# Row maxima of the attention scores as pairs of 64-row products

## The diff under test

The maxima's products use 64 rows and the high terms alone. The twelve are ordered as six pairs of equal width. The first of a pair takes its rows from QQ and KK (the head's own half), the second from a new stack QD, which holds the same high term of q in the other half, and the other half of KK. A pair is issued together, one product in each of the two PSUM banks, and waits for both reductions of the pair before.

```diff
@@ -802,9 +802,11 @@
 CHUNKS = [(Q, j, max(j * P, Q * 512), (Q + 1) * 512 - max(j * P, Q * 512)) for Q in range(2) for j in range(4 * Q + 4)]
 NC = len(CHUNKS)
 
-MAXES = [(i, k0, min((i + 1) * P - k0, 512)) for i in range(QT) for k0 in range(0, (i + 1) * P, 512)]
+MAXES = [(0, 0, 128), (4, 512, 128), (1, 0, 256), (5, 512, 256), (2, 0, 384), (6, 512, 384),
+         (3, 0, 512), (4, 0, 512), (5, 0, 512), (6, 0, 512), (7, 0, 512), (7, 512, 512)]
+assert sorted(MAXES) == [(i, k0, min((i + 1) * P - k0, 512)) for i in range(QT) for k0 in range(0, (i + 1) * P, 512)]
 assert len(MAXES) == NC
-MAX_AT = [2, 2, 1, 2, 1, 2, 1, 1, 0, 0, 0, 0]
+MAX_AT = [2, 2, 0, 2, 0, 2, 2, 2, 0, 0, 0, 0]
 assert sum(MAX_AT) == NC
 LAG = 4
 RF = 4
@@ -867,6 +869,7 @@
 
         QQ = [[sb(f"QQ{g}{s}", [P, T], FP16) for s in range(2)] for g in range(2)]
         KK = [[sb(f"KK{g}{s}", [P, T], FP16) for s in range(2)] for g in range(2)]
+        QD = [sb(f"QD{g}", [P, T], FP16) for g in range(2)]
         QM = [sb(f"QM{s}", [P, T], FP16) for s in range(2)]
         KM = [sb(f"KM{s}", [P, T], FP16) for s in range(2)]
         mx = sb("mx", [P, 2, QT])
@@ -1004,7 +1007,10 @@
 
             def build_qk(n, g):
 
-
+                sp.wait_ge(high_done, 4 * n + 2)
+                for s in range(2):
+                    own, other = halves_of(s)
+                    sp.dma_start(QD[g][other, :], QH[own, :]).then_inc(qk_stack[s], 16)
                 for operand, sources in ((QQ, (QH, QL)), (KK, (KH, KH))):
                     sp.wait_ge(low_done, 4 * n + (2 if operand is QQ else 4))
                     for s in range(2):
@@ -1122,7 +1128,7 @@
             act.wait_ge(proj_ps, 4 * n + part + 1)
             if part == 0:
                 for s in range(2):
-                    wait(act, qk_stack[s], 64 * n)
+                    wait(act, qk_stack[s], 80 * n)
                     wait(act, qm_stack[s], 32 * n)
             dst = (QH, KH)[part // 2]
             act.activation(dst[:, part % 2 * 512:(part % 2 + 1) * 512], ps_proj[part % 2], ACT.Copy,
@@ -1194,14 +1200,17 @@
             split_product(pe, ps_proj[part % 2], wqk_h[:, part // 2, :], wqk_l[:, part // 2, :],
                           high[:, bass.ds(col, 512)], low[:, bass.ds(col, 512)]).then_inc(proj_ps, 1)
 
-        def max_chunk(pe, n, g, s, t):
-            i, k0, cols = MAXES[t]
+        def max_pair(pe, n, g, s, t):
+
             k = NC * (2 * n + s) + t
+            own, other = (slice(0, HS), slice(HS, P)) if s == 0 else (slice(HS, P), slice(0, HS))
             if t == 0:
-                pe.wait_ge(qk_stack[s], 64 * n + 64)
-            wait(pe, mx_done, k - 1)
-            pe.matmul(ps_mx[t % 2][:, 0:cols], QQ[g][s][:, i * P:(i + 1) * P], KK[g][s][:, k0:k0 + cols],
-                      start=True, stop=True).then_inc(mx_ps, 1)
+                pe.wait_ge(qk_stack[s], 80 * n + 80)
+            wait(pe, mx_done, k)
+            for u, (operand, rows) in enumerate(((QQ[g][s], own), (QD[g], other))):
+                i, k0, cols = MAXES[t + u]
+                pe.matmul(ps_mx[u][:, 0:cols], operand[rows, i * P:(i + 1) * P], KK[g][s][rows, k0:k0 + cols],
+                          start=True, stop=True).then_inc(mx_ps, 1)
 
         def turn_max(pe, n, s):
             pe.wait_ge(mpair_done, 2 * n + s + 1)
@@ -1279,9 +1288,9 @@
             for t in range(NC):
                 scores(pe, n, g, s, t)
                 if not (last and s == 1):
-                    for _ in range(MAX_AT[t]):
-                        max_chunk(pe, nn, ng, ns, mt)
-                        mt += 1
+                    if MAX_AT[t]:
+                        max_pair(pe, nn, ng, ns, mt)
+                        mt += MAX_AT[t]
                 if t >= LAG:
                     values(pe, n, s, t - LAG)
                 elif s == 1:
@@ -1319,8 +1328,8 @@
                 wait(pe, vl_done, v - 3)
                 ts, cs = slice(v // 2 * P, (v // 2 + 1) * P), slice(v % 2 * 512, (v % 2 + 1) * 512)
                 split_product(pe, ps_v[v % 4][:, :], latT_h[:, ts], latT_l[:, ts], wv_h[:, cs], wv_l[:, cs]).then_inc(v_ps, 1)
-                if v in FIRST_MAX_AT:
-                    max_chunk(pe, 0, 0, 0, FIRST_MAX_AT.index(v))
+                if v in FIRST_MAX_AT and FIRST_MAX_AT.index(v) % 2 == 0:
+                    max_pair(pe, 0, 0, 0, FIRST_MAX_AT.index(v))
             turn_max(pe, 0, 0)
             pe.wait_ge(vl_done, 2 * NT)
             pe.wait_ge(ones_done, 1)
```

## The program it belongs to

```python
q = (x @ w_q).reshape(Bx, Tx, N_HEAD, HEAD_SIZE)
att = jnp.einsum('bqhd,bkhd->bhqk', q, k) * HEAD_SIZE ** -0.5
att = jnp.where(causal, att, -jnp.inf)
att = jax.nn.softmax(att, axis=-1)
y = jnp.einsum('bhqk,bkhd->bqhd', att, v)
```

## Baseline

| | |
|---|---|
| median of three runs | 928.24 us (927.75 to 928.64) |
| the profiled execution, its span | 929.13 us, 927.4 us |
| busy over the span: TensorE, ScalarE, VectorE, GpSimd | 767.2, 679.3, 657.6, 563.3 us |
| busy in 500:640 us (140 us): the same | 128.84, 130.08, 102.70, 102.10 us |
| granted TensorE clock in 300:640 us | 1.00 |
| row-maximum products, all | 384, 110.9 us busy, 330 ns each |
| 512-column reductions without a mask, all | 128, 87.6 us busy, 684 ns each |
| ScalarE's exponentials waiting for scores in 400:640 us | 9.6 + 6.3 us |

### One profiled run, no edit

How to read it: one execution, slowest core, us unless ns; L and a number is a source line. 1 busy time by engine, 2 the same in 40 slices (tenths; PEclk the granted TensorE clock), 3 DMA queues, 4 the chain that set the end, 5 groups by cost and what they waited for, 6 DMA issues and landing times. The chain is left out here.

```text
span 927.4 us, 25839 instructions
## 1 busy us (share of the span) xinstructions
PE 767.2 (83%) x7194; PEld 555.4 (60%) x7225; DVE 657.6 (71%) x2001; ACT 679.3 (73%) x1501; POOL 563.3 (61%) x670
## 2 busy tenths in 40 slices
PE   4889999107888999999999999999999776999980
PEld 4757777105555665666666666666566565667760
DVE  3858888456967777777777777777767257788873
ACT  2356777215789999999999999999999633767761
POOL 4357775221057786768676876778678625577741
PEclk9999999758989999999999999999999955999995
DMA  9111111342022132212231223213220080111115
GB/s 277 45 30 46 45 48 42 105 122 59 16 64 56 34 75 62 71 31 57 62 74 34 51 62 74 55 30 74 62 68 12 1 262 26 35 47 44 48 34 143
DMA packets 50368, 59.84 MB, mean 65 GB/s; under 512 B 8512, under 2 KB 30288, under 8 KB 50320
## 3 DMA queue, kind: packets, MB, share of 16 engines
q1 hardware_dynamic: 45328, 49.03, 20.7%
q0 software_dynamic: 4992, 10.23, 4.1%
HBM read 25.22 MB, written 8.26 MB: 36 GB/s over the span
## 5 line engine op out<-in xcount | busy, mean ns | idle before, releaser
L1061 POOL TENSOR_TENSOR at_Pl<-at_Pf,at_Ph 128x512 f16<-128x512 f32 (+3 forms) x384 | 345.3, 916 | 123.2 <-ACT at_Ph L1110 120.6
L1103 ACT ACTIVATE at_Pf<-at_bank,lnscale,at_unscale 128x512 f32<-128x512 f32 (+3 forms) x384 | 260.3, 678 | 35.3 <-PE at_bank L1226 20.9
L1110 ACT ACTIVATE at_Ph<-at_Pf 128x512 f16<-128x512 f32 (+3 forms) x384 | 199.3, 529 | 0.0
L1241 PE MATMUL at_bank<-at_V,at_Ph 128*128 (+1 forms) x1152 | 149.0, 193 | 12.6 <-POOL at_Pl L1061 10.2
L1369 DVE CUSTOM_DVE_ANT_0 at_mx_masked<-at_bank,maskrow 128x128 bf16<-128x128 f32 (+3 forms) x256 | 121.9, 486 | 49.2 <-PE at_bank L1203 47.9
L1243 PE MATMUL at_bank<-at_V,at_Ph 128*128 (+1 forms) x1152 | 145.7, 194 | 0.0
L1245 PE MATMUL at_bank<-at_V,at_Pl 128*128 (+1 forms) x1152 | 144.7, 195 | 0.0
L1218 PE MATMUL at_bank<-at_QQ,at_KK 128*128 128x512 f16 (+3 forms) x384 | 126.6, 330 | 14.8 <-ACT at_Pf L1103 14.3
L1241 PEld LDWEIGHTS at_bank<-at_V,at_Ph 128*128 128x128 f16 x1152 | 108.5, 98 | 49.4 <-POOL at_Pl L1061 25.3
L1222 PE MATMUL at_bank<-at_QM,at_KM 128*128 128x512 f16 (+3 forms) x384 | 125.5, 327 | 0.9 <-DVE at_QM L1403 0.9
L1243 PEld LDWEIGHTS at_bank<-at_V,at_Ph 128*128 128x128 f16 x1152 | 107.7, 97 | 17.0
(11 more groups left out here) (240 smaller groups left out, 1586.3 us busy)
## 6 DMA issues: line engine op xcount, KB each, us to landing
at_KK<-at_KH SPq DMA_DIRECT2D x64, 128.0 KB, 2.4
f_W<-in_L_ffn_W_dram SPq DMA_DIRECT2D x2, 2048.0 KB, 15.1
f_Yk<-y_rows SPq DMA_DIRECT2D x8, 512.0 KB, 6.1
at_QQ<-at_QH SPq DMA_DIRECT2D x32, 128.0 KB, 2.3
at_QQ<-at_QL SPq DMA_DIRECT2D x32, 128.0 KB, 2.4
at_QM<-at_QH SPq DMA_DIRECT2D x32, 128.0 KB, 2.2
at_KM<-at_KL SPq DMA_DIRECT2D x32, 128.0 KB, 2.4
xn_rows<-f_xn SPq DMA_DIRECT2D x4, 512.0 KB, 10.4
```

What stands on the lines that cost most here:

```text
L1061: pool.tensor_tensor(Pl[:, t % RP, 0:cols], Pf[:, t % RF, 0:cols], Ph[:, t % RP, 0:cols], ALU.subtract).then_inc(pl_done, 1)
L1103: act.activation(Pf[:, t % RF, 0:cols], ps_st[t % 2][:, o:o + cols], ACT.Exp, bias=c["lnscale"][:, 0:1], scale=unscale[:, 0:1]).then_inc(e ...
L1110: act.activation(Ph[:, (t - 1) % RP, 0:cols], Pf[:, (t - 1) % RF, 0:cols], ACT.Copy).then_inc(ph_done, 1)
L1241: pe.matmul(out, Ph[:, t % RP, b:b + P], V[:, bass.ds(at + HS, HS + 1)], start=first, stop=False, skip_group_check=True)
```

## On the chip

Change in run time: +1.9%.

| | median of 4 runs | span of the profiled execution |
|---|---|---|
| before | 928.44 us (927.75 to 928.91) | 927.4 us |
| after | 946.24 us (944.89 to 948.32) | 943.3 us |

The changed kernel is slower: ratio 1.0194, 95% interval 1.017 to 1.0218, 17.8 us by the medians. The forecast was 934 us in a range of 917 to 949. The direction and the range held; the size of the loss was three times the one forecast.

The account below looks back on a forecast made before the run. ScalarE (93% busy) and TensorE (92 to 93%) were taken to set the pace in attention; columns saved against row-count changes and pair waits, partly hidden by ScalarE's idle time, left 0.2 us a slot, 6 us: 934 us, range 917 to 949.

Parts of the forecast that it names:

- TensorE's balance: Per slot on TensorE: six pairs save 0.96 us of columns, twelve row-count changes cost 1.4 us, leaving it 0.5 us behind.
- twelve changes of row count: Each slot's switches between products over 128 rows and over 64: about 0.12 us each, 1.4 us a slot.
- the first of the two things added: The twelve switches a slot between 128-row and 64-row products on TensorE, 1.4 us a slot.
- the strongest way to a faster kernel: Row-count changes cost almost nothing: early chunks return 0.5 us a slot, late take 0.2, about 919 us; chance of faster 0.33.
- The wait for both reductions: Second thing added: a pair needs both banks, so waits for two 684 ns reductions plus its product, some 1.8 us a pair.
- three pairs in a row: Pairs at chunks 5, 6 and 7, some 1.8 us each, while ScalarE takes 1.2 us a chunk there.
- a lead of 0.7 us: TensorE's lead at chunk 8, against which that chunk's scores were to come about 1 us later.
- ScalarE's idle time: In the attention phase, mostly waiting for scores: 1 us a slot, expected to hide part of the pairs' delay.
- one slot for all: Every slot (one head, 12 key chunks) taken as 15 us, sixteen in 240 us, 32 in all.
- The forecast's 0.2 us a slot: Expected net loss per slot after gains, row-count changes, waits and ScalarE's idle time: 6 us in all.
- The early chunks: Chunks 0 to 4 of a slot: gain 0.8 us in columns, lose 0.7 us in changes of row count.
- The two stack copies: Two small additional copies per head pair, said to ride on an idle queue.

## Looking back

### Why the prediction was right in direction and wrong in size

**The main cause.** The changed kernel is 17.8 us slower, mainly because a pair of maximum products needs both PSUM banks and so waits until VectorE is through with both reductions of the pair before; TensorE and VectorE work in turns where they had overlapped. With the pairs' rows put back to 128 and only this wait kept the kernel took 944.78 us; with each product waiting for its own bank again it took 932.11 us, 12.7 us less. What is left of the change there, the new order, the chunks and the copies, costs the other 5.5 us, with no run that parts them. With 64-row pairs kept and each product waiting for its own bank the kernel took 938.33 us, 11.7 us above the kernel before timed beside it where the change as made was 17.8 us above: less comes back, because the late pairs then no longer run at the same time and still pay for their changes of row count. With the reductions cut to 64 columns in both kernels the whole change costs 2.8 us, and a slot takes 14.82 us with it and without it: the loss in the slots hangs on how long the reductions take.

**TensorE's balance: right in sign, and of almost no weight.** The prediction had 0.96 us a slot saved in columns and 1.4 us paid for twelve changes of row count, 0.12 us each. The trace after agrees closely. A 128-column product at 504.45 us would let the next start at 504.50; the pair starts at 504.61. The pair, 128 columns as well, holds the next product until 504.77 and not 504.66. That is 0.11 and 0.11 us, so about 1.3 us a slot. That the price agrees is in part luck: the 0.12 us had been read off fp32 products at 773 to 776 us, where the granted clock was 0.50, and was used for fp16 products in slots where it is 1.00.

```profile
504.45 0.22 PE L1235 MATMUL at_bank<-identb,negmask 128*128 128x128 bf16 x1
504.61 0.23 PE L1212 MATMUL at_bank<-at_KK,at_QQ 64*128 64x128 f16 x1
504.61 0.23 PE L1212 MATMUL at_bank<-at_KK,at_QD 64*128 64x128 f16 x1
504.77 0.20 PE L1250 MATMUL at_bank<-at_V,at_Ph 128*128 x1
```

The Trainium skill's page "TensorEngine Tiling (Array Packing)", section Key Properties, says that changing the tiling mode, unlike changing the tile, drains TensorE. The trace agrees: 0.11 us at each change, and nothing between the two products of a pair. But the prediction made this the first of the two things added and its absence the strongest way to a faster kernel. Putting 128-row products back, and with them no change of row count, moved the time from a ratio of 1.0194 to 1.0187.

**The wait for both reductions: named, and its price mis-sized.** The prediction had three pairs in a row 1.8 us apart, against 1.2 us a chunk on ScalarE, and chunk 8's scores about 1 us late against a lead of 0.7 us. The trace shows the pairs 1.9 and 1.8 us apart and ScalarE waiting 0.44 us at chunk 8, close to the 0.3 that this leaves. Three steps behind it failed:

- It stopped at chunk 8. In the slots of second heads an output product of 1 us stands behind chunk 8's scores and another behind chunk 10's. A TensorE without its lead passes them on to ScalarE, which waits 0.42 us more at chunk 9 and 0.36 at chunk 11 (0, 0 and 0.21 us before at these three chunks). This is the term of the sum that was mis-sized: 0.3 us became 1.0.
- It let ScalarE's idle time, 1 us a slot on average, hide part of the delay. That idle time lies mostly at the first chunks and in the slots that carry projections; in the kernel before ScalarE ran from chunk 4 to chunk 10 of a second-head slot with no gap. Idle time hides a delay only if it comes behind it.
- It took one slot for all. In the slots of first heads ScalarE has two more copies at chunks 5 and 6 and so keeps no faster pace than the pairs; these slots changed by less than 0.2 us. Those of second heads lost 1.0 us, measured from the exponential of chunk 10 to that of the next slot, and 1.3 us, measured from one write of the maxima into QM to the next. The forecast's 0.2 us a slot became 0.54 on average.

**The early chunks: not contradicted.** They were to gain 0.8 us in columns and lose 0.7 in changes. The first-head slots, which they should move, changed by 0.18 us, down by the writes into QM and up by the exponentials of chunk 10; no run has the early chunks alone.

**The two stack copies: right.** They land in 2.4 us like their neighbours, and no wait on them shows among the longest.

### What to carry to other kernels

A pair of products that fills two buffers at once also needs them free at once: it halves the columns that TensorE streams for them and takes away the overlap with the engine that empties them. Ask first which engine empties the buffers and how long it takes; here that was 1.4 us of reductions behind 0.2 us of product, and the saving was on the short side. The Trainium skill's "TensorEngine Tiling (Array Packing)", section PSUM Bottleneck, puts it as "Tiling speeds up TensorE but not PSUM evacuation"; this case agrees: a 512-column reduction took 683 ns behind the pairs and 684 ns before, and TensorE was idle for 40.6 us ahead of the pairs where it had been 6.1. And follow a delay past the chunk where it first shows, slot kind by slot kind, until there is slack behind it.

### What the runs showed that I had not expected

- Going back from row sharing to full products cost nothing: 192 pairs that each run in half the time of two full products, and a time that moves by less than its interval (1.0194, 1.017 to 1.0218, against 1.0187, 1.017 to 1.0204). The two changes of row count around a pair, 0.22 us, equal the 0.21 us that sharing saves at 512 columns, and exceed what it saves at 128, 256 and 384. Where the late pairs lost their sharing and kept the changes, the kernel took 938.33 us, 6.2 us more than the same kernel with full products.
- Two 64-row products on different halves of the rows start within 0.01 us of each other and both take 0.39 us for 512 columns, as one 128-row product does (0.38). The Trainium skill's "TensorE: Matmul & The Clock Gate", Part 3, gives about 4 ns for each further product that is packed into the array in this way, which the trace's hundredths of a us are in line with.
- Shortening the reductions made the kernel before faster as well, 927.41 to 919.44 us. VectorE is busy for only 71% of the span there, and TensorE waits for it in both kernels.
